# Block scale search of a fused decoder: GpSimd folds the squares of four of sixteen steps

**Profile.** How to read it: one execution, slowest core, us unless ns; L and a number is a source line. 1 busy time by engine, 2 the same in 40 slices (tenths; PEclk the granted TensorE clock), 3 DMA queues, 4 the chain that set the end, 5 groups by cost and what they waited for, 6 DMA issues and landing times. The chain is left out here.

```text
span 1257.8 us, 15681 instructions; the slowest of 8 cores (1244.9 to 1257.8 us)
## 1 busy us (share of the span) xinstructions
PE 898.5 (71%) x5216; PEld 443.8 (35%) x5216; DVE 906.5 (72%) x1515; ACT 666.0 (53%) x1252; POOL 404.6 (32%) x378
## 2 busy tenths in 40 slices
PE   2787778886254667775889577788776686868957
PEld 0233333333121223322543223344434553326534
DVE  5557777677487778888888768978958697755650
ACT  3666554564365456764497455543655423754621
POOL 3522131221255235543565333300000005953800
PEclk9668778989577788997899889999877797988969
DMA  8100100000263020113841100001220002423500
GB/s 225 52 1 0 26 9 17 18 17 18 100 194 126 9 68 26 35 35 124 262 142 34 59 1 18 1 1 67 101 100 22 1 1 88 147 76 114 158 9 17
DMA packets 28683, 79.14 MB, mean 63 GB/s; under 512 B 6174, under 2 KB 7839, under 8 KB 24636
## 3 DMA queue, kind: packets, MB, share of 16 engines
q1 hardware_dynamic: 22188, 67.38, 16.9%
q10 hardware_dynamic: 6416, 10.76, 3.2%
HBM read 69.20 MB, written 0.52 MB: 55 GB/s over the span
## 5 line engine op out<-in xcount | busy, mean ns | idle before, releaser
L288 POOL TENSOR_SCALAR ss_below<-ss_unit 128x1024 uint8<-128x1024 f32 x256 | 291.0, 1137 | 481.1 <-PE psum L314 414.0
L311 PE MATMUL psum<-ss_stack,ss_minus 128*64 128x512 f16 x1024 | 239.6, 432 | 147.8 <-ACT ss_error L358 109.8
L394 DVE TENSOR_REDUCE ss_errors<-ss_error 128x16 f32<-128x1024 f32 x256 | 300.1, 1212 | 43.7 <-ACT ss_error L358 39.1
L358 ACT ACTIVATE ss_error<-psum 128x512 f32<-128x512 f32 x512 | 272.9, 607 | 72.2 <-PE psum L314 50.0
L314 PE MATMUL psum<-ss_below,ss_add 128*64 128x512 fp8e4 x1024 | 237.2, 426 | 0.0
L311 PEld LDWEIGHTS psum<-ss_stack,ss_minus 128*64 128x64 f16 x1024 | 70.2, 117 | 302.6 <-issue 236.1
L314 PEld LDWEIGHTS psum<-ss_below,ss_add 128*64 128x64 bf16 x1024 | 73.5, 120 | 31.0 <-issue 18.6
L2322 POOL CAST gq_ident<-ident 128x128 f16<-128x128 f32 x1 | 0.3, 289 | 229.7 <-POOLq L64 229.7
L776 PE MATMUL psum<-gat_probs_t,gat_feat 128*64 128x512 f32 (+1 forms) x128 | 58.6, 615 | 12.8 <-ACT gat_sum_t L888 12.8
L1873 DVE MAX8 th_top<-th_work 128x8 f32<-128x512 f32 x80 | 54.8, 686 | 0.1
L1875 DVE MATCH_REPLACE8 th_work<-th_top,th_work 128x512 f32<-128x512 f32 x80 | 54.1, 676 | 0.0
(11 more groups left out here) (461 smaller groups left out, 1839.5 us busy)
## 6 DMA issues: line engine op xcount, KB each, us to landing
ss_w<-in_w_quantised SPq DMA_DIRECT2D x16, 512.0 KB, 3.9
ss_stack<-ss_halves ACTq DMA_DIRECT2D x64, 128.0 KB, 2.4
bf_whole<-in_d_w SPq DMA_DIRECT2D x4, 1024.0 KB, 7.4
le_store<-in_d_w SPq DMA_DIRECT2D x4, 1024.0 KB
lw_wq<-in_Wq SPq DMA_DIRECT2D x4, 1024.0 KB, 8.2
out_weights<-in_Wo SPq DMA_DIRECT2D x4, 1024.0 KB, 6.5
ss_w<-in_w_quantised SPq DMA_DIRECT2D x4, 1024.0 KB, 4.9
ss_unit<-in_w_quantised SPq DMA_DIRECT2D x4, 1024.0 KB, 5.7
```

Source lines behind the costliest of these rows:

```text
L288: self.nc.gpsimd.tensor_scalar(self.below[:, n % self.RING, :], self.unit[:, g % self.UNITS, :], -1.0 / (FIRST + s), QMAX, ALU.mult, ALU.a ...
L311: nc.tensor.matmul(acc[half(row), :], self.minus[:], self.stack[:, g % self.UNITS, row, at], start=True, stop=False)
L358: self.nc.scalar.activation(self.error[:, n % self.ERRORS, k * 512:(k + 1) * 512], self.psum[:, self.bank_of[2 * n + k], :], ACT.Square, b ...
L394: nc.vector.tensor_reduce(self.errors[:, g % 2, :, s], self.blocks(self.error[:, n % self.ERRORS, :]), AX.X, ALU.add).then_inc(self.summed, 1)
```

**Starting point.**

| | value |
|---|---|
| median of 3 runs | 1264.35 us (1263.92 to 1270.85) |
| profiled execution, its own time | 1259.6 us |
| its span | 1257.8 us (cores: 1244.9 to 1257.8) |
| mean granted TensorE clock of its cores | 0.852 to 0.870 |
| busy, TensorE | 898.5 us (71%) |
| busy, VectorE | 906.5 us (72%) |
| busy, ScalarE | 666.0 us (53%) |
| busy, GpSimd | 404.6 us (32%) |
| first and last start of a block sum (line 394) | 35.6 and 852.6 us |

**Computes.**

```python
wb = w.reshape(O, I // 64, 64)
amax = jnp.max(jnp.abs(wb), axis=-1, keepdims=True)
base = jnp.maximum(amax, 1e-08) / QMAX                    # QMAX = 15
for s in np.linspace(0.4, 1.0, 16):
    scale = base * s
    deq = jnp.clip(jnp.round(wb / scale), -QMAX, QMAX) * scale
    err = jnp.sum((deq - wb) ** 2, axis=-1, keepdims=True)
    upd = err < best_err
    best_err = jnp.where(upd, err, best_err)
    best_scale = jnp.where(upd, scale, best_scale)
```

**Change tried.** In steps 0, 3, 8 and 12 of the 16 of each tile, GpSimd adds the upper 32 squares of every block to the lower 32, in place, in float32, after it has written the levels of the step four later. VectorE then sums 32 elements for each block in these steps, after a wait on GpSimd in the place of the wait on ScalarE. That is 64 of 256 steps.

```diff
+    FOLDED = (0, 3, 8, 12)
...
+        self.folded = st.sem("ss_folded")
...
             self.nc.gpsimd.tensor_scalar(self.below[:, n % self.RING, :], self.unit[:, g % self.UNITS, :],
                                          -1.0 / (FIRST + s), QMAX, ALU.mult, ALU.add).then_inc(self.rounds, 1)
+        m = n - self.SUM
+        if m >= 0 and m % SHRINKS in self.FOLDED:
+            pool.wait_ge(self.squared, 2 * m + 2)
+            error = self.blocks(self.error[:, m % self.ERRORS, :])
+            self.nc.gpsimd.tensor_tensor(error[:, :, 0:BLOCK // 2], error[:, :, 0:BLOCK // 2],
+                                         error[:, :, BLOCK // 2:], ALU.add).then_inc(self.folded, 1)
...
         n = i - self.SUM
         if 0 <= n < self.STEPS:
             g, s = self.tile_and_shrink(n)
-            dve.wait_ge(self.squared, 2 * n + 2)
+            width = BLOCK
+            if s in self.FOLDED:
+                dve.wait_ge(self.folded, g * len(self.FOLDED) + self.FOLDED.index(s) + 1)
+                width = BLOCK // 2
+            else:
+                dve.wait_ge(self.squared, 2 * n + 2)
             nc.vector.tensor_reduce(self.errors[:, g % 2, :, s],
-                                    self.blocks(self.error[:, n % self.ERRORS, :]),
+                                    self.blocks(self.error[:, n % self.ERRORS, :])[:, :, 0:width],
                                     AX.X, ALU.add).then_inc(self.summed, 1)
```

**Estimate beforehand.** VectorE was taken as the fullest engine where the scale search runs densest. Of 34 us saved there, 13 us came off the path, less 4 us of hand-over: net 9 to 10 us, so 1254 us, range 1240 to 1268.

**Outcome.** The edit cost 0.93% of the run time.

The changed kernel takes 1273.46 us in the median of 20 runs (1269.77 to 1326.31), the kernel before 1262.17 us in the median of 20 beside them: a ratio of 1.0093, 95% interval 1.0074 to 1.0112. The change costs 0.9%, about 12 us. In the profiled execution the cores' spans lie between 1244.9 and 1257.8 us before and between 1261.6 and 1272.8 us after. Comparisons leave out runs in which one die ran at a lower clock; of one experiment (the chain of small adds) two runs remain, so it has no interval.

What follows compares the result with a forecast made beforehand.

Steps and rivals of the forecast that it cites:

- hand-over: At folded sums where VectorE already waits for squares, it now also waits for GpSimd; some 5 places, 4 us lost.
- The saving: Halving the elements of 64 VectorE block sums saves 535 ns each, 34 us of VectorE in all.
- off the path: The part of VectorE's 34 us that falls where VectorE binds and so shortens the kernel: 13 us.
- the fullest engine: VectorE where the scale search runs densest, 43.50 of 50 us, and in the stage at 650 us, 42.00 of 50.
- Contention: GpSimd's two-input adds slow VectorE; with late folds about 1280 us; slower by over 1% had chance 0.11.
- late folds: Late folds stall stage chains sharing VectorE's order: 64 at 0.5 us over the saving, about 1280 us.
- the way to the other side: Strongest case for a slower kernel: slowed VectorE and late folds, about 1280 us; slower by over 1%: 0.11.
- The lead: GpSimd's order costs it lead, but the ring keeps it about four steps ahead, more than TensorE uses.

Runs made afterwards that it cites:

- the chain of small adds: The change with each fold made of four dependent one-column adds, against the kernel before: 1262.8 and 1266.1 us, beside 1258.0 to 1268.1 us.
- the short sums alone: Against the kernel before, GpSimd folds nothing and VectorE sums only the lower 32 squares per block in 64 steps: 1254.91 us, ratio 0.9917.

**Why the prediction was wrong.**

The forecast was 1254 us, 9 to 10 us faster than before, with a range of 1240 to 1268 us; the kernel took 1273.5 us, 0.93% slower. The main cause is the hand-over: VectorE, in its own order, waits for a fold that takes GpSimd 1.27 us, in 17 places on the slowest core. With the same short sums and almost the same two-input work on GpSimd (464 columns for 512, on other data), but nobody waiting for it, the kernel took 0.9958 of the time before; with the hand-over it took 1.0093. That is 17 us.

- **The saving** was forecast as 535 ns for each of 64 sums, 34 us, with 13 us of it off the path. Short sums take 680 ns for 1211, 531 ns less, and with the short sums alone the kernel took 0.9917 of the time, 10.5 us less. The size held. One of its reasons was misread: in the stretch from 650 to 700 us VectorE was called the fullest engine with 42.00 of 50 us, but TensorE was busy for 45.93.
- **The hand-over** is the step that failed: "some 5 such places cost 4 us". VectorE waited for squares 22 times on the slowest core before, and 5 is what a quarter of the sums gets if such waits are spread evenly. They aren't even. Before, each core had 19 to 21 sums with a wait of over 0.3 us, and 9 of them were at the steps that were to be folded: steps 0 and 8 stand right before VectorE's builds and choices, where it has caught up with ScalarE. The forecast also took only places where VectorE already waited for squares; with the change it waited as well where the squares had come before it was free, in 8 of the 17 waits for folds on the slowest core. Of these waits 27 us lie past the end of the squares (mean of the cores): 17.8 us for the folds themselves, and 9.3 us until they started, nearly all in three places, the start of the search and the starts of two stages, where the fold stands in GpSimd's program behind writes of levels. Only the first part is shown to cost: with a fold of one column the late starts stayed (9.4 us), and the kernel took 0.9872 of the time. Measured in the kernel's time the hand-over took 17 us where 4 were forecast.
- **Contention**, GpSimd's work holding up VectorE's two-input instructions, was named together with late folds as the way to the other side, and left out of the sum. The 1280 us given for it don't come out of their own numbers: 64 folds at 0.5 us are 32 us, which is about 1296 us. It is real and smaller: VectorE's busy time outside the block sums went from 606.7 to 615.7 us with the change (mean of the eight cores). With adds on other data that nobody waited for, the kernel took 1.0073 of the time with full sums (9 us more), and 0.9958 against 0.9917 with short ones (5 us more). The page titled SBUF — State Buffer of the Trainium skill, under its section on SBUF's two separate sides, says that a VectorE instruction with two SBUF inputs and a GpSimd instruction that reads SBUF exclude each other for a whole instruction. The trace agrees: a two-input build of 1.22 us took 1.65 us behind GpSimd's write of levels, and the fold behind it 2.12 us for 1.27.
- **The lead** of GpSimd was taken to suffice, and it did. TensorE waited 11.7 us for levels, 11.1 us before (slowest core of each); with a fold of one column at the same places in the same order the kernel took 0.9872 of the time.

The terms as measured: 10.5 us saved, 5 us of contention, 17 us of hand-over, together 12 us slower. Each is the step from one kernel to the next, so that they add up says nothing of whether they are right, and with full sums the contention term was 9 us. The granted clock is inside these terms: in the mean of the compared runs and all cores it was 0.866 without the hand-over and 0.860 with it, and TensorE was busy for 889.0 and 898.9 us for the same matmuls. No run shows how much of the 17 us came by way of the clock, or whether the waits lowered it. The hand-over and contention terms do not stand alone either: with the folded steps at 1, 2, 4 and 9, the waits for folds fell from 47.6 to 11.3 us, yet VectorE's other instructions took 27.0 us longer than with the change, and the kernel took 1.0129 of the time. Whether other steps would avoid both wasn't tried, nor was a later place for the folded sums in VectorE's order.

That the length of the hand-over costs also without contention is what a fold of 16 elements says, done once (0.25 us) or as a chain of four that wait for one another (1.22 us). Done once it was 16 us faster than the kernel before, as a chain 2 to 6 us slower, in the two runs there are. Why the single small fold was ahead of the short sums alone (0.9872 against 0.9917, overlapping intervals) stays open.

**What to carry to other kernels.**

Work that is moved to another engine for one that still needs its result costs up to the full time of the helper wherever the first engine has caught up: here 1.27 us of GpSimd in the path for 0.53 us of VectorE. So count the places where the consumer already waits, or has less in hand than the helper takes, by step and not as a share of a total. A late start of the helper at the first step of a stage shows up as a long wait (the fold began 2.3 and 4.4 us late at two of them here), but a long wait need not cost: with a short fold these waits stayed and the kernel got faster. Then see which two-input instructions the helper's work will run beside, as moving it away from the waits may put it there.

**What the runs showed of the hardware.**

- GpSimd's add of two float32 inputs of 512 columns takes 1.25 to 1.28 us undisturbed (mean 1372 ns with disturbed ones), against 692 ns for a like VectorE instruction. That is 1.8 times; the GPSIMD Engine Reference of the Trainium skill, in its section on performance versus the Vector engine, has roughly 2 times for elementwise work. An add of 16 columns still takes 0.25 us.
- Small VectorE instructions with two inputs are held up too, and they stand in dependent chains. A product of 128x4 took at most 164 ns before and up to 876 ns with the change, in one of its four executions; that one ran beside four writes of levels by GpSimd (535.85 to 540.28 us), and no fold (minimum, median, maximum; before, then after):

```profile
L1337 DVE TENSOR_TENSOR bf_squares<-bf_centred x4: 161/162/164, 442.9 to 530.5; 128x4 f32<-128x4 f32 x4
```

```profile
L1350 DVE TENSOR_TENSOR bf_squares<-bf_centred x4: 161/164/876, 446.3 to 537.2; 128x4 f32<-128x4 f32 x4
```

- VectorE's block sums, with one input, were untouched by GpSimd's work: those over 1024 columns took 1211 or 1212 ns in the mean in every kernel.
